# Segment numbers by TensorE, one-hot tables at other steps, and new step orders in a gated cross-attention kernel

## What was changed

1. The four broadcast DMAs into `seg_i` and both clamps are gone. The small load `seg_t` (each partition's own 32 numbers) becomes ScalarE's first DMA. VectorE clamps it once into `seg_c` (fp16). `segments_out` on TensorE makes, for each of 8 tiles of a batch, a matmul of a broadcast column of `seg_c` with the identity, which lays the numbers along the free axis on 80 partitions in PSUM. `spread_seg` copies them to `seg_b`: batches 0 to 2 on VectorE, batch 3 on ScalarE. All that stands in the prologue; 12 idle transposes go out for it.
2. The key and value tables of batches 1 to 3 are made in steps 2 to 4. One-hot tables are made in halves of two offsets: batch 0 whole in the prologue, batch 1 in step 3, batch 2 in step 7, batch 3 in steps 9 and 11.
3. The first norm's second half of batch 0 goes from VectorE to ScalarE; ScalarE has one such piece in the prologue, two each in steps 2 and 3 and one in each of steps 4 to 11, ahead of the second value copy. The second norm is on ScalarE for pairs 0, 3, 5, 7, 9, 10, 11, 13.
4. TensorE's step begins with `gather_k`, and makes the queries before `transpose_xn2`. VectorE's step has `largest` last, behind `shift`. `wout_amax` is in steps 13 and 14, `wout_levels` inside step 15.
5. In the drain two transposes go to other PSUM banks, the last pair's transpose and projection go ahead of the input weight's transposes, `win_amax(1)` and `win_levels(1)` go behind the largest value's spread, pair 14's statistics go to VectorE, and `win_back(1)` goes into `expand(0)`, behind its fourth chunk.
6. `inv_std1` on GpSimd stands at steps 4, 7 and 12 instead of 3, 7 and 11, and waits for more pieces.

The diff, cut:

```diff
+        seg_b = Region(base + HID - 2 * NB * LQ, 2 * NB * LQ).put("seg_b", [U, NB * LQ], BF16)
...
-        ACT_FROM, ACT_TO = 8, NP - 2
+        LN2_ACT = (0, 3, 5, 7, 9, 10, 11, 13)
...
-            for b in range(1, NB):
-                sp.dma_start(seg_i[:, b * LQ:(b + 1) * LQ], seg[b].partition_broadcast(U)).then_inc(s_segb[b], 16)
...
-                    pool.wait_ge(s_ssq1, 4 * (n - 1))
+                    pool.wait_ge(s_ssq1, 4 * n - 2)
...
-            pool.wait_ge(s_oh, 2)
-            for b in range(1, NB):
-                clamp_seg(b)
             for i in range(2, NP + 4):
-                if i in (3, 7, 11):
-                    b = (i + 1) // 4
+                if i in (4, 7, 12):
+                    b = (4, 7, 12).index(i) + 1
                     inv_std1(b + 1, slice(b * TB, (b + 1) * TB))
...
+            def spread_seg(b):
+                act.wait_ge(s_segp, b + 1)
+                copy(seg_b[:, b * LQ:(b + 1) * LQ], bank01[0:U, :]).then_inc(s_sega, 1)
...
+            FIRST1 = {2: 2, 3: 4, 4: 6, 5: 7, 6: 8, 7: 9, 8: 10, 9: 11, 10: 12, 11: 13}
+            SECOND1 = {2: 3, 3: 5}
...
+            def segments_out(dst, b):
+                for t in range(TB):
+                    n = b * TB + t
+                    mm = pe.matmul(dst[0:U, t * P:(t + 1) * P], seg_c[:, n:n + 1].broadcast_to([P, U]), ident16[:],
+                                   start=True, stop=True)
+                mm.then_inc(s_segp, 1)
+
             pe.wait_ge(s_ident, 2)
-            idle_work(14)
+            idle_work(8)
+            pe.wait_ge(s_segc, 1)
+            segments_out(bank01, 0)
             pe.wait_ge(s_ctx, 32)
...
-            idle_work(6)
+            segments_out(bank23, 1)
+            pe.wait_ge(s_segd, 1)
+            segments_out(bank01, 2)
+            pe.wait_ge(s_segd, 2)
...
             def step(i, k):
+                if on(1):
+                    gather_k(i - 1, 0)
                 if on(0):
                     transpose_x(i, k)
+                if 2 <= i <= NB:
+                    pe.wait_ge(s_kvlo, i - 1)
+                    project_kv(i - 1)
                 if on(1):
-                    gather_k(i - 1, 0)
                     gather_v(i - 1, 0)
+                if on(0):
+                    queries(i, k)
                 if on(6):
                     transpose_xn2(i - 6, k, (s_xT, i + 1) if on(0) else (s_oT, i - 3))
-                if on(0):
-                    queries(i, k)
...
+            ONEHOT_A = {7: 2, 9: 3, 3: 1}
+            ONEHOT_B = {7: 2, 11: 3, 3: 1}
+            WOUT_AT = (13, 14)
...
+                        if f:
+                            pe.wait_ge(s_x1, NP)
+                            win_back(1)
                         pe.wait_ge(s_w8, 2 * f // FC + 1)
```

More of the change, by code:

```diff
@@ L230, in flamingo_kernel, with act_pairs @@
         kv_ap = [(bank23, 0), (bank67, 512), (bank67, 512), (bank67, 512)]
-        ACT_FROM, ACT_TO = 8, NP - 2
+        LN2_ACT = (0, 3, 5, 7, 9, 10, 11, 13)
         def on_act(u):
-            return ACT_FROM <= u <= ACT_TO
+            return u in LN2_ACT
+        def act_pairs(u):
+            return sum(p < u for p in LN2_ACT)
         def dve_pairs(u):
-            return min(u, ACT_FROM)
+            return u - act_pairs(u)
         ON_ACT = (3, FC - 1)
@@ L1067, in softmax_end, with step @@
                 probs(u, k)
-            def step(i, k, between=None, then=None):
+            def step(i, k):
                 on = lambda lag: lag <= i < NP + lag
@@ L1072, in step @@
                     qk(i - 1, 1 - k, 0)
-                if on(2):
+                if 2 <= i <= NB:
+                    kv_scales(i - 1)
+                if on(2) and i > 2:
                     softmax_end(i - 2, k)
+                if i == WOUT_AT[1] + 1:
+                    wout_levels()
                 if on(1):
                     qk_sum(i - 1, 1 - k, 0)
-                if between is not None:
-                    between()
                 if on(4) and i > 4:
                     residual(i - 4, k)
-                    if not on_act(i - 4):
-                        stats2(i - 4, k)
+                if 2 <= i <= NB:
+                    kv_low(i - 1)
+                if on(4) and i > 4 and not on_act(i - 4):
+                    stats2(i - 4, k)
                 if on(5):
@@ L1086, in step @@
                     qk(i - 1, 1 - k, 1)
+                if i == 4:
+                    dve.wait_ge(s_tanh, 1)
+                    residual(0, 0)
+                    if not on_act(0):
+                        stats2(0, 0)
+                        aggregate(0, 0)
+                if i in WOUT_AT:
+                    wout_amax(i - WOUT_AT[0])
                 if on(4) and i > 4 and not on_act(i - 4):
@@ L1090, in step @@
                     qk_sum(i - 1, 1 - k, 1)
-                if then is not None:
-                    then()
-                if on(5):
-                    largest(i - 5, 1 - k)
+                if i in ONEHOT_A:
+                    onehot_half(ONEHOT_A[i], 0)
                 if on(1):
@@ L1152, in win_levels @@
                 dve.tensor_scalar(sc_win[:, v], sc_win[:, v], W_LEVELS, None, ALU.mult).then_inc(s_winsc, 1)
+            clamp_segments()
+            spread_seg(0, bank01)
+            spread_seg(1, bank23)
             dve.wait_ge(s_jo, 1)
+            spread_seg(2, bank01)
             stats1(0)
-            clamp_first_seg()
             kv_scales(0)
-            make_onehot(0, slice(0, 2 * P))
+            batch_onehot(0)
             kv_low(0)
+            dve.wait_ge(s_segc, 1)
+            for off in range(KW):
+                ins = dve.tensor_scalar(neg[:, :, off], seg_c[:], float(off), NEG, ALU.is_lt, ALU.mult)
+            ins.then_inc(s_neg, 1)
             qk(0, 0, 0)
             qk_sum(0, 0, 0)
-            kv_scales(1)
-            make_onehot(0, slice(2 * P, LQ))
-            kv_low(1)
             qk(0, 0, 1)
             qk_sum(0, 0, 1)
-            stats1(1)
-            dve.wait_ge(s_segt, 16)
-            link(dve.tensor_scalar(seg_f[:], seg_t[:], 0.0, None, ALU.max))
-            for off in range(KW):
-                ins = dve.tensor_scalar(neg[:, :, off], seg_f[:], float(off), NEG, ALU.is_lt, ALU.mult)
-            ins.then_inc(s_neg, 1)
             dve.wait_ge(s_neg, 1)
@@ L1176, in _ @@
             shift(0, 0)
-            step(2, 0)
-            step(3, 1, between=lambda: kv_scales(2), then=lambda: kv_low(2))
-            batch_onehot(1)
-            step(4, 0, between=lambda: kv_scales(3), then=lambda: kv_low(3))
-            dve.wait_ge(s_tanh, 1)
+            ONEHOT_A = {7: 2, 9: 3, 3: 1}
+            ONEHOT_B = {7: 2, 11: 3, 3: 1}
+            WOUT_AT = (13, 14)
             def top_of(psum, ready, out):
```

249 lines of the change are left out of this document (128 added, 121 removed).

## The program it belongs to

```python
def _L0_xattn_ref(q, kv_src, seg_id, Wq, Wkv, Wo):
    qh = _split_heads(q @ Wq.T)                  # 16 heads of 16
    k, v = jnp.split(kv_src @ Wkv.T, 2, axis=-1)
    gather = seg_id[:, :, None] - jnp.arange(4)  # the segment and the 3 before it
    neg_mask = gather < 0
    gc = jnp.clip(gather, 0, lkv - 1)
    scores = einsum(qh, k[gc]) * SCALE; scores = where(neg_mask, -inf, scores)
    return (einsum(softmax(scores), v[gc])) @ Wo.T
x = x + tanh(g_xattn) * xattn(layernorm(x), ctx, seg, Wq, Wkv, Wo)
x = x + tanh(g_ffn) * ffn(layernorm(x), W_in, b_in, W_out, b_out)
# ffn: 8-bit weights, 16-bit activations; the scale of each quantisation is the largest value of the whole tensor
```

## The kernel as it stood

| | us |
|---|---|
| median of 3 runs | 350.57 (347.54 to 353.82) |
| profiled execution, its time | 350.2 |
| profiled execution, its span | 348.4 |
| start to first multiplication of step 5 | 74.86 |
| steps 5 to 16 | 74.86 to 189.95 |
| drain, until the first quantised group is ready | 189.95 to 216.85 |
| expand | 216.85 to 278.95 |
| contract and last store | 278.95 to 348.4 |

### Profiler output for the unedited kernel

One profiled execution on the slowest core, in us unless ns is written; L12 is line 12 of the kernel. 1 busy time (PEld: TensorE's weight loads), 2 busy tenths in 40 slices (PEclk: granted clock), 3 DMA queues, 4 the chain that ended last, 5 costly groups with the idle time before them and its releaser, 6 DMA issues. The chain is left out here.

```text
span 348.4 us, 5982 instructions
## 1 busy us (share of the span) xinstructions
PE 288.4 (83%) x1831; PEld 214.5 (62%) x1831; DVE 289.8 (83%) x545; ACT 252.5 (72%) x518; POOL 173.9 (50%) x149
## 2 busy tenths in 40 slices
PE   7866867498989987988895753998999949999994
PEld 6554546387768776877684642443344428888883
DVE  0859599649999998999989757389989879999993
ACT  3655683247868866688786478798599969999990
POOL 1204996629999969899899600220532500110000
PEclk9995999679999998999999695699899989999999
DMA  7993000000000000000000000101122100454535
GB/s 237 308 388 118 1 0 2 0 0 3 0 3 1 2 0 0 3 0 1 2 0 4 0 0 1 62 0 60 60 91 90 60 2 0 64 67 79 95 60 122
DMA packets 7126, 17.29 MB, mean 50 GB/s; under 512 B 1334, under 2 KB 3838, under 8 KB 6718
## 3 DMA queue, kind: packets, MB, share of 16 engines
q1 hardware_dynamic: 4591, 12.31, 9.8%
q0 software_dynamic: 1008, 3.67, 6.9%
q10 hardware_dynamic: 1503, 1.02, 1.1%
HBM read 9.13 MB, written 7.86 MB: 49 GB/s over the span
## 5 line engine op out<-in xcount | busy, mean ns | idle before, releaser
L729 PE MATMUL bank<-kvtab,onehot 80*128 80x256 f16 x512 | 65.7, 277 | 6.8 <-DVE prod L1001 5.6
L321 POOL TENSOR_TENSOR vsel<-vsel,pr 128x1024 f32<-128x1024 f32 x31 | 60.1, 1937 | 14.1 <-DVE pr L1037 13.9
L729 PEld LDWEIGHTS bank<-kvtab,onehot 80*128 80x128 bf16 x512 | 50.1, 99 | 17.9 <-DVE prod L1001 6.9
L617 ACT ACTIVATE hidden<-bank,bin__58,zscale 128x512 f32 x64 | 49.8, 778 | 10.1 <-PE bank L898 5.1
L898 PE MATMUL bank<-xhi,win 128*128 128x512 f16 x128 | 51.1, 399 | 1.9 <-DVE xlo L1268 1.9
L898 PE MATMUL bank<-xlo,win 128*128 128x512 f16 x128 | 50.9, 398 | 0.0
L1001 DVE TENSOR_TENSOR prod<-bank,q 128x1024 f32<-128x1024 f32 x32 | 38.9, 1217 | 11.5 <-PE bank L729 11.2
L1333 DVE SCALAR_TENSOR_TENSOR hlo<-hq,rel_wout,hhi 128x512 f16<-128x512 int16 x64 | 45.6, 742 | 0.0
L1273 DVE TENSOR_REDUCE hmax<-hidden (+1 forms) x31 | 36.5, 1213 | 9.9 <-ACT hidden L617 9.8
L749 PE MATMUL bank<-woT,oT 128*128 128x256 f32 x128 | 36.9, 438 | 7.8 <-DVE kvtab L1137 4.2
L361 POOL TENSOR_TENSOR xres<-xres,bout 128x1024 f32<-128x1024 f32 x8 | 18.9, 2362 | 47.4 <-DVE xlo L1268 47.4
(11 more groups left out here) (150 smaller groups left out, 503.6 us busy)
## 6 DMA issues: line engine op xcount, KB each, us to landing
out_dram<-xres SPq DMA_DIRECT2D x7, 512.0 KB, 2.6
out_dram<-y POOLq DMA_DIRECT2D x7, 512.0 KB, 5.4
xres<-in_x_dram SPq DMA_DIRECT2D x3, 1024.0 KB, 19.1
xres<-in_x_dram SPq DMA_DIRECT2D x2, 512.0 KB, 7.8
win_ld<-in_L_ffn_W_in_dram SPq DMA_DIRECT2D x1, 1024.0 KB, 11.1
wout_ld<-in_L_ffn_W_out_dram SPq DMA_DIRECT2D x1, 1024.0 KB, 23.4
seg_i<-in_itok_BxS_dram SPq DMA_DIRECT2D x3, 320.0 KB, 13.1
wkv_ld<-in_L_xattn_Wkv_dram SPq DMA_DIRECT2D x1, 512.0 KB, 4.7
```

The source lines that it names most:

```text
L321: pool.tensor_tensor(v3, v3, pr[k][:, t].rearrange("p o h -> p (o h)").unsqueeze(2).broadcast_to([P, KW * H, HD]), ALU.mult).then_inc(s_pv, 1)
L617: act.activation(hidden[:, g, f, :], bank, ACT.Gelu, bias=bin_[:, f:f + 1], scale=zscale[:, f:f + 1]).then_inc(s_h, 1)
L729: mm = pe.matmul(dst[:, off * D:(off + 1) * D], onehot[:, off, bass.ds(tile * P, P)], kvtab[:, b, part, col:col + D], start=(part == 0), s ...
```

## Expected

VectorE and TensorE, each 83% busy, were taken not to bound the whole: the loop was tight, the beginning loose. 15.4 + 0.2 + 2.5 - 1.8 = 16.3 us off 350.2 gave 333.9, forecast 334, range 326 to 342.

## On the chip

Change in run time: -3.5%.

The changed kernel takes 336.36 us (median of 4 runs, 336.22 to 337.7) against 349.61 (4 runs of the kernel before); the ratio is 0.9649, with a 95% interval of 0.9588 to 0.971. Its profiled execution has a span of 334.4 us against 348.4. The forecast was 334, with 326 to 342 as the range. It started from a median of 350.57; by the medians the change won 13.2 us, by the ratio 12.2.

The account below looks back on a forecast made before the run.

Parts of the forecast that it names:

- The beginning: Prologue to step 5: step 5 would begin at 59.4 us against 74.86, 15.4 us gained.
- The load's place in its queue: Prologue: `seg_t` issued first takes 4.6 us and lands at 5.3; behind three others 11.2 us, landing at 11.9.
- Case A: Rival: the beginning stays loose, 342 us, by half clock in steps 2 to 4 (7.5) or late `seg_t` (6.6); chance 0.17.
- Steps 5 to 16: The settled loop: 0.2 us gained in sum, between 4 lost and 4 won.
- the charge for the tables: Steps 5 to 16: batch 2's table meets busy GpSimd, 5.3 for 3.06 (2.3 lost); batch 3's halves lose 1.0 us.
- Case B: Rival: the tables don't collide with GpSimd and take 3.0 us, the loop's waits vanish; 327 us, chance 0.15.
- The second term: Steps 5 to 16: 4.0 us won, 3.2 from idle time and 0.8 from one pair's statistics.
- case D: Rival: ScalarE becomes the bound in the loop and exp starts late; 358 us at 2 us per step, chance 0.02.
- The rule about the shared port pair: VectorE and GpSimd lock a port pair exclusively, so every table costs 5.3 us where GpSimd works.
- The drain: After the loop: 2.5 us gained on 26.90, 0 to 4, from the last projection's earlier place and `win_amax(1)`'s move.
- the signs of being right: What would confirm the forecast; for the drain, a length of 24 to 25 us.
- The expansion: After the drain: `win_back(1)` behind 16 matmuls starts GELU at 8.1 us, before 4.9; 1.8 us lost, 0 to 3.

## Review

### Why the prediction was right, and which of its steps were not

**The beginning held.** Step 5 was forecast at 59.4 and came at 58.48, 16.4 us gained for 15.4. On the way: `seg_c` 4.80 for 5.3, first spread ended 7.4 for 7.4, third 12.3 for 11.4, first product 19.29 for 18.6, step 3 at 34.63 for 34.1, step 4 at 47.12 for 48.2. Two terms were off and small: the spreads of batches 1 and 2 came later (VectorE waited 2.58 us for TensorE and each took 1.2 us), and the table of batch 1 cost 4.1 us, not the 5.3 of the earlier trace rows. The load's place in its queue, taken as 4.6 us to landing between bounds of 4.7 and 11.2, was the right reading of the earlier trace rows: `seg_t` landed in 4.1 first in the queue and in 9.9 behind the others.

**Case A's half clock exists.** The trace of the changed kernel had none in step 4; the traces with `largest` and with `win_back(1)` ahead did, at a granted clock of 0.76 and the same instructions in that step, and there it cost 2.8 us. The forecast's bound (1.9 us for each of two projections) was about right.

**Steps 5 to 16 failed: 0.2 us gained was forecast, between 4 lost and 4 won, and 5.1 were lost** (3.5 in the second execution of the same kernel). It is two of that part's terms. The first is the charge for the tables: 2.3 for batch 2 and 1.0 for batch 3, 3.3 in all. Measured are 5.0 (11.0 less 6.0): 2.7 for batch 2, whose table took 5.75 us for the forecast 5.3, and 2.3 for batch 3 (5.27 for 2.96). To that comes 1.0 at `wout_levels` (3.5 us for 2.5), which the sum did not contain. The case of 5.34 us had been read as the price "where GpSimd works" and kept for batches 1 and 2, while batch 3, whose row had stood in the settled loop at 2.96, was charged 1.0 for being cut in two. But no table in a step has a price of its own: each of its operations costs 0.53 us when GpSimd rests, and up to 2.16 when it begins under `weigh_v`. Halves put behind the last sum and behind `shift` stand where GpSimd is weighing, and four such places cost more than two. The row of 3.06 us, which the prediction read as "half busy", stood beside GpSimd's additions of 1.26 and 0.79 us, and the one of 5.34 beside a `weigh_v`. Case B, tables at 3.0 us that don't collide, is refuted by the same rows.

The second term is the 4.0 us to be won from idle time and from one pair's statistics. VectorE's idle time in these steps went from 5.5 to 4.75, 0.8 instead of 3.2. `largest` behind `shift`, on which that hung, changes nothing measurable in either direction; the keys are still late, as the waits say:

```profile
DVE prod L1022 <- PE bank L746: 3.2, 6, 1.0
```

Six waits of up to 1.0 us, 3.2 together. That TensorE's clock was low in step 8 (a projection of 3.62 us at 94.65; 9.68 us at a granted clock of 0.65, against 8.82 at 0.81 in the second execution) is to be seen; that it caused these waits was not tested. VectorE waited for ScalarE nowhere in these steps, so case D did not come. Of VectorE's 5.8 us more work, 5.0 (tables) + 1.0 (levels) - 1.1 (statistics) accounts for 4.9; 0.9 stays unexplained.

**The rule about the shared port pair held and went further than it was used.** The Trainium skill (SBUF — State Buffer, Who interferes with whom) says that VectorE and GpSimd take that pair as an exclusive lock. The rows agree: 0.53 us alone, 2.16 beside `weigh_v`, and blocked operations that end 0.03 to 0.3 us behind GpSimd's own end. An operation on 8 numbers a partition paid 1.7 us for it, one on 1024 paid 1.6. The prediction had used the rule on the whole tables of batches 1 and 2 only.

**The drain** won 3.8 for 2.5, within 0 to 4, and took 23.1 us where the signs of being right had said 24 to 25. No run took its parts asunder, so what it won is measured and its cause is not shown.

**The expansion** was forecast 1.8 lost. The GELU did come later, 7.07 us behind the data (forecast 8.1, before 4.89), but against the kernel before little is to be seen of it at `w_i`: 15.5 us behind the data, before 15.7. The kernel before had its GELU early and then held up by matmuls at low clock (0.78 granted from the data to `w_i`, against 0.92). Moving `win_back(1)` says that the place costs 2.1 us at `w_i` in one pair of traces and 0.8 in the other, and 2.6 to 4.5 in the whole time. So the direction was right, and the cost in the whole time is above the term; how much of it comes from the order alone is open.

**The sum came out in part by luck: the errors offset.** The loop was 5.3 us worse than forecast; the beginning (1.0), the drain (1.3) and what lies behind it (1.1 lost for 1.8, so 0.7) were better by 3.0 together. That leaves 14.0 of spans for the forecast's 16.3, the error of the loop more than half offset. The range would have held without that (334 + 5.3 = 339.3), but not the nearness of the forecast.

### What to carry over

An operation's duration in a trace belongs to its place in the order, not only to its shape: before moving a short VectorE operation, look at what GpSimd runs at the new place, and put it where GpSimd still waits for VectorE. Here that was worth 7.8 us (tables and levels together), more than half of what the whole change won. A part that takes work off an idle engine or queue may give nothing by itself (1.003 here); whether the new order needed it was not tried. And check a sum stage by stage, since a total can be right by errors of both signs.

### What was unexpected of the hardware

- VectorE's `TENSOR_SCALAR` on SBUF data was held up by GpSimd for a time that has little to do with its size: 80x1024 in bf16 takes 0.53 to 2.16 us, 128x128 in fp32 0.29 to 1.85, 128x8 in fp32 0.17 to 1.90. But on 128x1 it stayed at 0.2 inside `weigh_v`. `RECIPROCAL` on 128x32 stayed at 0.35 in all sixteen, and the products of 1024 columns with the keys in PSUM at 1.21 to 1.23.
- The collision can cost both sides: GpSimd's weighting of 128x1024, 1.93 us by its median, took 2.22 once, where it began under a table operation.
- A load of 16 KB needed 4.1 us when first in its queue and 9.9 behind three others.
- The same instructions in a step can take different times by TensorE's granted clock: step 4 took 11.4 us at 1.00 and 14.2 at 0.76 in kernels that differ only behind it.
